# Second expert bias fetched per tile and added at the PSUM read; bf16 copies of the multi attention made by GpSimd

**Trace summary.** The page is one execution under the profiler, slowest core; times in us unless marked ns, Lnnn a source line. Parts: engine busy times, 40 slices in busy tenths (PEclk is TensorE's granted clock), DMA queues, the critical chain, the costliest instruction groups (busy, mean ns, idle before and its releaser), DMA issues. The chain is left out here.

```text
span 2936.1 us, 58798 instructions
## 1 busy us (share of the span) xinstructions
PE 2507.0 (85%) x23285; PEld 1065.6 (36%) x23285; DVE 2074.9 (71%) x3120; ACT 1767.4 (60%) x3510; POOL 659.3 (22%) x611
## 2 busy tenths in 40 slices
PE   3796789988889889998899888898899988998844
PEld 1222223363225433263233632254332632336234
DVE  4856978578775878668794888758786687847520
ACT  1562577557665577557675576655775576745813
POOL 4000032016120250203320151202401042202123
PEclk9997899999999999999999999999999999999957
DMA  4002220273114530164202730145301732037034
GB/s 117 4 1 49 35 56 15 83 195 73 19 57 129 124 74 2 59 194 89 42 16 90 192 76 12 59 136 115 74 2 59 204 82 39 17 96 186 14 108 134
DMA packets 172042, 229.30 MB, mean 78 GB/s; under 512 B 29680, under 2 KB 101520, under 8 KB 171664
## 3 DMA queue, kind: packets, MB, share of 16 engines
q1 hardware_dynamic: 163600, 208.90, 28.3%
q0 software_dynamic: 8192, 16.79, 2.0%
HBM read 173.39 MB, written 51.31 MB: 77 GB/s over the span
## 5 line engine op out<-in xcount | busy, mean ns | idle before, releaser
L1444 DVE TENSOR_REDUCE blockmax<-ps 128x2 f32<-128x1024 f32 x1152 | 1353.3, 1220 | 255.6 <-PE ps L786 195.0
L1253 ACT ACTIVATE prob<-ps 128x512 f32<-128x512 f32 x2048 | 1114.7, 599 | 505.4 <-PE ps L826 474.4
L826 PE MATMUL ps<-qs,ks 99*32 99x512 bf16 x8192 | 720.6, 393 | 50.3 <-ACT prob L1253 20.1
L826 PEld LDWEIGHTS ps<-qs,ks 99*32 99x32 bf16 x8192 | 200.4, 95 | 695.0 <-ACT prob L1253 601.4
L623 POOL TENSOR_TENSOR rs<-vn,vec 128x1 f32<-128x1 f32 (+1 forms) x40 | 40.2, 1005 | 1471.6 <-DVE vn L1389 1048.3
L1303 ACT ACTIVATE prob<-ps,b1t 128x128 f32<-128x128 f32 x736 | 209.8, 368 | 162.4 <-PE ps L1083 162.4
L983 PE MATMUL ps<-prob,va_a 128*32 128x512 f32 x2048 | 273.4, 609 | 1.4 <-ACT oatt L1245 0.4
L983 PE MATMUL ps<-prob,va_b 128*32 128x512 f32 x1984 | 271.1, 619 | 1.7 <-ACT oatt L1245 1.6
L1281 ACT ACTIVATE prob<-ps 128x1024 f32<-128x1024 f32 x128 | 130.3, 1023 | 162.0 <-PE ps L1040 94.5
L674 POOL DMA_INDIRECT x_dram<-ta,slot_u x128 | 124.3, 971 | 300.9 <-DVE slot_u L1664 264.3
L1036 PE MATMUL ps<-routed,km 64*128 64x512 f32 x512 | 151.3, 669 | 15.8 <-DMA mrow<-maxrow 15.8
(11 more groups left out here) (245 smaller groups left out, 3180.5 us busy)
## 6 DMA issues: line engine op xcount, KB each, us to landing
parts_dram<-parts SPq DMA_DIRECT2D x32, 768.0 KB, 5.7
ks<-parts_dram SPq DMA_DIRECT2D x192, 128.0 KB, 4.2
qs<-parts_dram SPq DMA_DIRECT2D x384, 64.0 KB, 3.8
shared<-in_w SPq DMA_DIRECT2D x96, 256.0 KB, 3.2
prob<-in_w SPq DMA_DIRECT2D x96, 256.0 KB, 3.3
routed<-in_w SPq DMA_DIRECT2D x80, 256.0 KB, 3.5
xe<-in_w SPq DMA_DIRECT2D x48, 256.0 KB, 3.3
oatt<-in_w SPq DMA_DIRECT2D x48, 256.0 KB, 3.1
```

The lines of the kernel that those rows point to most:

```text
L826: mm = pe.matmul(out[at:at + 32], weight[:, at:at + 32], src, start=start, stop=stop)
L1253: act.activation(prob[:, n % 3, h, :], ps[:, SC + h % 2, :], ACT.Exp, scale=HD ** -0.5).then_inc(exp_done[a], 1)
L1444: dve.tensor_reduce(cells, banks, AX.X, ALU.max).then_inc(blocks_used[f], 1)
```

**Old kernel.**

- measured time: 2937.8 us (2935.14 to 2938.2)
- profiled execution, its span: 2937.9 us, 2936.1 us
- TensorE busy: 2507.0 us (85%)
- VectorE busy: 2074.9 us (71%)
- ScalarE busy: 1767.4 us (60%)
- GpSimd busy: 659.3 us (22%)
- TensorE clock granted over the span: 0.955 of full speed
- hardware queue q1: 163600 packets, 208.90 MB, 28.3% of 16 engines' span
- instructions: 58798

**Computes.**

```python
def group_of_layers(x):                       # x: (8, 128, 32, 32) f32, image by image
    x = conv_layer(x)                         # group norms, spatial gate, 8-head attention over 1024 positions,
                                              # a "multi" attention of 2 heads of 64, feed forward, group norm
    t = tokens(x)                             # (8, 1024, 128)
    t = t + attention(layernorm(t), w_qkv)    # 8 heads of 16
    return image(t + moe(layernorm(t)))

# in conv_layer, the multi attention
for wqm, wkm, wvm in ((wq0, wk0, wv0), (wq1, wk1, wv1)):
    qm, km, vm = msh @ wqm.T, enc @ wkm.T, enc @ wvm.T
    sc = einsum('bqd,bkd->bqk', qm, km) / sqrt(64)
    parts.append(einsum('bqk,bkd->bqd', softmax(sc), vm))

def moe(x):                                   # 8 experts, top 2, hidden 512
    w = softmax(x @ gate_w + gate_b)
    top_w, top_idx = top_k(w, 2)
    gate_output = (one_hot(top_idx) * top_w[..., None]).sum(-2)
    h = gelu(einsum('td,edh->teh', x, w1) + b1)
    expert_out = einsum('teh,ehd->ted', h, w2) + b2
    return einsum('ted,te->td', expert_out, gate_output)
```

**Modification.** The gates are no longer transposed, and the matrix product of gates and second biases (with its ScalarE read and its VectorE add into `toke`) is gone. Instead SyncE fetches, with each tile's two weight matrices, the expert's row of `b2` broadcast to 128 partitions (64 KB) into `bias_y`, and the VectorE instruction that took the results out of PSUM adds it. The second ScalarE read of km and qm, which made the bf16 copies, is replaced by a GpSimd copy from the f32 tile in SBUF. A memset and a constant's load at the start go too.

```diff
 CONV_WINDOW = {... 18: ["qm1"],
-               19: ["slots"], 20: ["tra1"], 21: ["turn_a1_3"], 24: ["trg0"], 25: ["trg1"], 26: ["b20"],
-               27: ["b21"], 28: ["tra2"], 29: ["turn_a1_4"]}
+               19: ["slots"], 20: ["tra1"], 21: ["turn_a1_3"], 28: ["tra2"], 29: ["turn_a1_4"]}
...
-LAST_NORM = ("tro", "trn", "logits", "slots", "trg", "b2")
+LAST_NORM = ("tro", "trn", "logits", "slots")
...
-        low = sb("low", [96, S])
-        gate_t = low[0:NE, :]
+        bias_y = sb("bias_y", [P, 3, HALF])
...
             def fetch(i):
...
+                g = i // GROUP
+                if g >= 3 and i % GROUP == 0:
+                    sp.wait_ge(y_used, g - 2)
+                sp.dma_start(bias_y[:, g % 3, i % GROUP * P:(i % GROUP + 1) * P],
+                             b2[bass.ds(e, 1), :].to_broadcast([P, P])).then_inc(weights_ready[k], 16)
...
+            def high_parts_of_multi():
+
+                for x, high, full in (("k", kmh, km), ("q", qmh, qm)):
+                    for h in range(2):
+                        pool.wait_ge(small_free, small[f"{x}m{h}"])
+                        pool.tensor_copy(high[:, cols(h)], full[:, cols(h)]).then_inc(done["multi_high"], 1)
...
+            if conv:
+                high_parts_of_multi()
+            if experts:
                 pool.wait_ge(done["slots"], 1)
...
                 if d == HEAD_PAIRS:
-                    pe.wait_ge(small_free, small["km1"])
-                    pe.wait_ge(small_free, small["qm1"])
+                    pe.wait_ge(done["multi_high"], 4)
...
-                elif name.startswith("trg"):
-                    h = int(name[3:])
-                    pe.wait_ge(done["gates"], 1)
-                    mm = transposes(SM, lambda t: gate[:, 4 * h + t, :], rows=NE)
...
-                elif name.startswith("b2"):
-                    h = int(name[2:])
-                    pe.wait_ge(small_free, small[f"trg{h}"])
-                    for t in range(4):
-                        tt = 4 * h + t
-                        mm = by_groups(ps[:, SM, t * P:(t + 1) * P], low[:, tt * P:(tt + 1) * P], b2w[:, :])
...
-                pe.wait_ge(weights_ready[k], 32 * (i // WBUFS + 1))
+                pe.wait_ge(weights_ready[k], 48 * (i // WBUFS + 1))
...
-                    read_small(km[:, cols(h)], ps[:, SM, :], name, "")
-                    act.activation(kmh[:, cols(h)], ps[:, SM, :], ACT.Copy).then_inc(small_free, 1)
+                    read_small(km[:, cols(h)], ps[:, SM, :], name, "", free=True)
...
-                    read_small(qm[:, cols(h)], ps[:, SM, :], name, "", scale=0.5)
-                    act.activation(qmh[:, cols(h)], ps[:, SM, :], ACT.Copy, scale=0.5).then_inc(small_free, 1)
+                    read_small(qm[:, cols(h)], ps[:, SM, :], name, "", free=True, scale=0.5)
...
-                elif name.startswith("trg"):
-                    read_small(gate_t[:, cols(int(name[3:]))], ps[0:NE, SM, :], name, "", free=True)
...
-                elif name.startswith("b2"):
-                    read_small(name)
-                    tv = toke[:, 4 * h:4 * h + 4, :].rearrange("p t c -> p (t c)")
-                    dve.tensor_tensor(tv, tv, ps[:, SM, :], ALU.add).then_inc(small_free, 1)
-                    freed(name)
...
-                dve.tensor_copy(rows_y[g % 2][:, 0:n], ps[:, SC + 2 + g % 2, 0:n]).then_inc(y_used, 1)
+                dve.tensor_tensor(rows_y[g % 2][:, 0:n], ps[:, SC + 2 + g % 2, 0:n], bias_y[:, g % 3, 0:n], ALU.add
+                                  ).then_inc(y_used, 1)
```

More of the change, by code:

```diff
@@ L216, in build @@
         vec_b2 = sb("vec_b2", [P, len(VECTORS)])
-        b2w = sb("b2w", [96, P])
         gww = sb("gww", [P, NE])
@@ L356, in build @@
             "ff1_half", "tanh_ff", "ff_act", "ff2_half", "outp_half", "trx_half", "trn_half", "kb_half", "qb_half", "ff2", "outp", "post_stats", "post_var", "post_rstd",
-            "xr", "tok", "ln_var_b", "ln_rstd_b", "ln_b", "xh_b",
+            "xr", "multi_high", "tok", "ln_var_b", "ln_rstd_b", "ln_b", "xh_b",
             "k1_b", "k_rem_b", "k2_b", "k3_b", "q1_b", "q_rem_b", "q2_b", "q3_b",
@@ L397, in _ @@
                 loads = ((wt[:, :, :], wts), (vec[:, :], vecs), (posw[:, :], pos), (sa1w[:, :], sa1),
-                         (sa2w[:, :, :], sa2), (b1w[:, :, :], b1), (b2w[:, :], b2),
+                         (sa2w[:, :, :], sa2), (b1w[:, :, :], b1),
                          (gww[:, :], gw), (gbw[:, :, :], gb), (iow[:, :, :], iota))
@@ L402, in _ @@
                     sp.dma_start(dst, src).then_inc(weights_in, 16)
-                sp.wait_ge(consts_set, 7)
+                sp.wait_ge(consts_set, 6)
                 for q in range(4):
@@ L434, in _ @@
                 dve.memset(conv_in[:, :, :], 0.0).then_inc(consts_set, 1)
-                dve.memset(low[:, :], 0.0).then_inc(consts_set, 1)
                 dve.memset(ks[ROWS:ROWS + 3, 0:1, :, :], 1.0).then_inc(consts_set, 1)
@@ L440, in _ @@
                 dve.memset(vec_b2[:, :], 0.0).then_inc(consts_set, 1)
-                dve.wait_ge(weights_in, 16 * 18)
+                dve.wait_ge(weights_in, 16 * 17)
                 for i, name in enumerate(("ff_b1", "sa_b1", "sa_b2", "sa_b3")):
@@ L461, in _ @@
                 dve.memset(stripes[:, :, HD:2 * HD], 0.0).then_inc(consts_set, 1)
+                dve.wait_ge(consts_set, 16)
+                dve.tensor_tensor(ta[:, P:2 * P], ta[:, 0:P], w("ident"), ALU.mult).then_inc(consts_set, 1)
                 dve.wait_ge(consts_set, 17)
-                dve.tensor_tensor(ta[:, P:2 * P], ta[:, 0:P], w("ident"), ALU.mult).then_inc(consts_set, 1)
-                dve.wait_ge(consts_set, 18)
                 dve.tensor_reduce(even[:, :], ta[:, P:2 * P], AX.X, ALU.add).then_inc(consts_set, 1)
@@ L467, in _ @@
                 dve.tensor_copy(w("wqm0")[:, MD:P], w("wqm1")[:, MD:P]).then_inc(consts_set, 1)
-                dve.wait_ge(consts_set, 21)
+                dve.wait_ge(consts_set, 20)
         def sync_program(sp, img, conv, experts, token, front, small):
```

**Estimate beforehand.** Each attention step was taken to be as long as its slowest engine among TensorE, ScalarE and VectorE. 2937.8 - 10 (km and qm steps) - 11 (gates and bias steps) + 2 (expert stages) gave about 2919 us, range 2908 to 2932.

**Effect.** About level: a run takes 0.39% less time than it did.

The changed kernel takes 2923.71 us (median of 7 runs, 2919.17 to 2930.63) against 2936.19 us before on the same occasions (7 runs, 2932.31 to 2938.98): a ratio of 0.9961, 95% interval 0.9950 to 0.9971, 12.5 us less. The profiled execution took 2919.84 us, near the lowest of those runs, so its stages add up to some 18 us less than before where the medians give 12.5 us.

The account below looks back on a forecast made before the run.

Parts of the forecast that it names:

- the steps that read km and qm: Four attention steps per conv stage: TensorE sets the step at about 3.2 us; 0.3 us a step, about 10 us saved.
- The steps with gates and biases: Attention steps with gates' transposes and bias products: perhaps 1.6 us won in each of seven conv stages, about 11 us.
- The expert stage: 23 more fetches of 64 KB in about 70 us, 10% more bytes: allowed 0.3 us a stage, 2 us in all.
- The last block: The same gate and bias work lies beside the scatter there, so removing it is worth nothing.
- The strongest way to slower: Expert stages: 81 ns packets fill 15 us of 16 engines, some 5 us more each, about 2957 us; slower 0.09.

**Why the prediction was right, and where it was not.**

The forecast was 2919 us within 2908 to 2932; measured was 2923.7 us, 12.5 us less than before. The direction was right, and so was the place of the gain: it comes from shorter attention steps in the conv stages. The sizes of the terms were not, and the price was paid in other places than forecast.

The main cause of the 12.5 us is the bias part of the change: the expert's bias row is fetched per tile and added at the PSUM read, so that the gates' transposes, the bias products and VectorE's adds are gone from the attention steps. With the whole change the fourteen attention steps from step 16 to step 30 of a conv stage take 44.48 us instead of 47.41 us; with the bias part alone they take 45.19 us, with the GpSimd copies alone 46.69 us. The value products of steps 16 and 30 of the seventh conv stage, before:

```profile
2180.29 1.04 PE L983 MATMUL ps<-prob,va_a 128*32 128x512 f32 x8
...
2227.70 1.03 PE L983 MATMUL ps<-prob,va_a 128*32 128x512 f32 x8
```

and after:

```profile
2160.53 1.04 PE L983 MATMUL ps<-prob,va_a 128*32 128x512 f32 x8
...
2205.01 1.03 PE L983 MATMUL ps<-prob,va_a 128*32 128x512 f32 x8
```

The mean distance of successive multi stages in the loop, one image, is 337.9 to 339.2 us in the traces of all six kernels with the bias part, and 341.3 to 342.1 us in four traces of three kernels without it. This rests on the traces: as whole kernels the bias part alone (2934.0 us) and the copies alone (2934.6 us) measured no gain, and only both together did. First products of successive multi stages, before:

```profile
1551.15 1.86 PE L1036 MATMUL ps<-routed,km 64*128 64x512 f32 x4 [1.97 <-DMA mrow<-maxrow]
...
1892.49 1.86 PE L1036 MATMUL ps<-routed,km 64*128 64x512 f32 x4 [1.98 <-DMA mrow<-maxrow]
```

and after:

```profile
1534.84 1.13 PE L1036 MATMUL ps<-routed,km 64*128 64x512 f32 x4 [1.97 <-DMA mrow<-maxrow]
...
1873.33 1.13 PE L1036 MATMUL ps<-routed,km 64*128 64x512 f32 x4 [1.95 <-DMA mrow<-maxrow]
...
2211.11 1.13 PE L1036 MATMUL ps<-routed,km 64*128 64x512 f32 x4 [1.97 <-DMA mrow<-maxrow]
```

341.3 us before; 338.5 and 337.8 us after. Between the second and the seventh multi stage the fourteen steps are 2.9 us shorter in the mean and the multi stages 1.3 us (44.8 to 43.5 us, at full clock), while the other stages are 1.5 us longer. So what the clock gives at the multi stage is lost again in other stages, and the image is shorter by about what the steps lost, 2.7 us.

Point by point:

- TensorE was to set the steps that read km and qm once ScalarE's second read was gone, for 1.2 us a conv stage and 10 us in all: failed in size. The copies alone shorten the steps by 0.72 us, because VectorE, which has two reductions of 1.2 us and the routing work there, becomes the slowest. The sum also took the GpSimd copies as free, and they are not: beside them a VectorE CAST takes 0.61 us instead of 0.18 us and a pair of TENSOR_TENSOR instructions 0.79 us instead of 0.35 us. How much of the missing 0.5 us that makes, no run separates. The kernel with the copies alone measured 0.9995, no gain in the time: its shorter steps were followed by longer half-clock stretches at the multi stage (0.57 and 0.50 granted over its first 6 us).
- The steps with gates and biases were to give 1.6 us in each of seven stages, 11 us: too small. They give 2.22 us, about 15.5 us in all. Two steps without extra work take 2.67 us, not 2.9 us, where they took 3.41 us; the steps around them give the other 0.7 us. That the two misses cancel is luck: 2.8 us a stage was forecast, 2.93 us measured.
- The expert stage was to lose 0.3 us each time, 2 us in all: it lost nothing. In 70 us of it the DMA share went from 0.79 to 0.80 and the engines did the same work.
- The last block was to gain nothing: right for the work removed, but the sum forgot that the added fetches are also there, with less to hide them. Its tiles took 54.3 us instead of 49.0 us. SyncE needs 2.10 us a tile where it needed 1.58 us, for 1.79 us of work. Issuing the bias from ScalarE brought 2.5 us back, and fetching it for 16 rows instead of 128 brought 2.8 us; each is about half, and the two were not tried together.
- Not foreseen: in the last conv stage six issues of SyncE take 6.88 us instead of 4.09 us and TensorE waits 2.8 us longer. It is there in all six kernels with the bias fetch (the last step of that stage is 6.0 to 6.3 us instead of 3.4 us) and in none without. In the same block, the first code behind the loop over the images, TensorE and VectorE stop for 1.98 and 1.35 us without a wait that the profile shows; these stops too are in all six and in none without. The bias part alone has a third one, of 2.29 us on ScalarE. With them the image up to the eighth multi stage is 4.6 us longer than the mean of the five ahead of it after the change, and 10.1 us longer with the bias part alone, where it was 0.4 us longer before. That these engines wait for instructions is likely and not shown.
- The strongest way to slower, packets of 81 ns that fill the DMA engines, did not come: each added 512-byte packet took some 42 ns, and in the expert stage the DMA share rose by 0.01.

Eight conv stages by the measured steps (0.72 x 8 + 2.22 x 7 = 21 us), 1 us of setup (a memset of 0.91 us is gone), minus 5.2 us in the last block's tiles and 4.2 us in the image up to the eighth multi stage, make 13 us less; the medians gave 12.5 us and the profiled executions 18 us. So close an agreement is luck, for the sum leaves out TensorE's clock. Where it falls differs from kernel to kernel: at the start of the multi stage TensorE waits 1.97 us in both traces, and the clock granted for the next 3.2 us is 0.52 before and 1.00 after:

```profile
1551.30:1554.50 3.20, 3.20 (x14) 0.46 (x14) 0.00 (x0) 0.00 (x0) 0.00 (x0) 0.52 0.54 169
```

```profile
1534.90:1538.10 3.20, 3.20 (x18) 0.79 (x18) 0.00 (x0) 0.75 (x2) 0.00 (x0) 1.00 0.52 167
```

Of the clock's two levels this is 1.2 against 2.4 GHz. Seven products that nobody reads, put into that wait, took 8.6 us off the kernel before and 10 us off the bias part alone. The Trainium skill (TensorE: Matmul & The Clock Gate, What's actually happening) says that the throttled clock is the default and that activity releases it; the products agree with that. The bias part alone, with steps 2.22 us shorter, ran in 2934 us without those products and in 2924 us with them. In their traces 6.2 us of the difference lie in half-clock stretches of the multi and expert stages; without the products its median run took 5 us more than its profiled run, and where was not traced.

**What to carry to other kernels.**

Price work that is removed by the step it stands in, and name the engine that is slowest once it is gone: four copies off ScalarE gave 0.5 us of an expected 1.2 us in their own steps because VectorE was next. Look also at what the moved work does to its new neighbours: beside a GpSimd copy a VectorE CAST took 0.61 us instead of 0.18 us. When a transfer is added per tile, count the issuing queue's time per tile against the work per tile in every block, also in the one that has nothing else to do: 2.10 us against 1.79 us went with 5 us lost in the last block, half of which came back with another issuing engine, and the seven other expert stages lost nothing. Differences of some microseconds in 3 ms can be the clock's, or those of stops outside the loop: look at the granted level by stage, and at the one image that differs from the others, before a part of a change is called worthless.

**What the runs showed of the hardware that was not expected.**

- The same 1.97 us of idle TensorE was followed by half clock in six of the seven later multi stages of the kernel before (one took 43.5 us, five 45.1 us, one 46.2 us), and by full clock in all six that had such a wait in the kernel after.
- Keeping the clock up at one place moved a half-clock stretch to another: with seven unread products ahead of each, multi stages took 43.5 us instead of 45.1 us, and six of seven expert stages 75.6 us instead of 74.0 us.
- A fetch of 64 KB by broadcasting one 512-byte row took some 42 ns a packet and 0.52 us of SyncE.
- Beside a GpSimd copy of 128x512 (0.61 us), a VectorE CAST of 128x16 took 0.61 us instead of 0.18 us, in seven blocks of seven.
- A single 8 KB packet of instructions lies in a gap of 3.3 to 3.6 us between two DMA issues, in six traces of six with the bias fetch.
